# A graph network's edge stage: VectorE's work of a turn woven, offsets loaded for two groups, sums in two PSUM banks

## What was changed

In each slot VectorE now issues, four times in turn, one chain step, one addition and one one-hot. The wait for a chain step stands ahead of the next step instead of right behind the step. The chain spreads over seven slots of four steps instead of six. Additions run six slots behind instead of five, their offsets are loaded for two groups at once, and the combining matmuls write into two PSUM banks in turn and wait for the additions of two groups before. The semaphore `q_done` goes; GpSimd and the DMA queue wait for `links` instead.

```diff
@@ -1417,9 +1417,9 @@
         def edge_mlp():
             q_landed, put = ([sem(f"{n}{u}") for u in range(2)] for n in ("e_q", "e_put"))
             slots_in = [sem(f"e_slots_in{b}") for b in range(4)]
-            (table_in, attr_in, q_done, links, part1, part2, part3, rest1, rest2, t_ps, t_sb, ot_ps, ot_sb, read, z_ps, h1_sb,
+            (table_in, attr_in, links, part1, part2, part3, rest1, rest2, t_ps, t_sb, ot_ps, ot_sb, read, z_ps, h1_sb,
              z2_ps, m_sb, source, hot_sb, s_ps, added) = (
-                sem(f"e_{n}") for n in ("table_in", "attr_in", "q_done", "links", "part1", "part2", "part3", "rest1", "rest2",
+                sem(f"e_{n}") for n in ("table_in", "attr_in", "links", "part1", "part2", "part3", "rest1", "rest2",
                                         "t_ps", "t_sb", "ot_ps", "ot_sb", "read", "z_ps", "h1_sb", "z2_ps", "m_sb", "source",
                                         "hot_sb", "s_ps", "added"))
             LINKS = 4 + CE
@@ -1437,7 +1437,7 @@
             lane_i, lane_sq = xt[:, X1 + 16:X1 + 16 + CE].bitcast(i32), xt[:, X1 + 16 + CE:X1 + 16 + 2 * CE]
             assert X1 + 16 + 2 * CE <= NP
             ZP, Z2 = PS[0:2], PS[2:4]
-            TP, OTP, AP = PS[4][:, :].bitcast(bf16), PS[5], PS[6]
+            TP, OTP, AP = PS[4][:, :].bitcast(bf16), PS[5], PS[6:8]
             ALL = NGROUPS // BLOCK
             REST = NGROUPS - ALL * BLOCK
 
@@ -1478,7 +1478,7 @@
 
                     def turn(i, u, c, m, first, more):
                         if more:
-                            wait_counts(sp, (q_done, c + 1))
+                            wait_counts(sp, (links, (c + 1) * LINKS))
                             load_q(c + 2, u)
                         if m is not None:
                             wait_counts(sp, (put[0], i * (16 * CE) + u * (16 * CE)), (put[1], i * (16 * CE)))
@@ -1519,7 +1519,7 @@
                 @block.gpsimd
                 def _(pool):
                     def chunk(i, u, c, first):
-                        wait_counts(pool, (q_done, c + 1), (part3, c + 1))
+                        wait_counts(pool, (links, (c + 1) * LINKS), (part3, c + 1))
                         for k in range(CE):
                             nc.gpsimd.indirect_dma_start(slots, rows(put_at[:, u, k:k + 1]), RB[u][:, k, :], None)\
                                 .then_inc(put[u], 16)
@@ -1549,17 +1549,16 @@
                         dve.wait_ge(links, c * LINKS + 4)
                         nc.vector.tensor_tensor(RBH[v][:, :, at + 1], lane_sq, RBH[v][:, :, at], ALU.subtract)
 
-                    def extend(i, c, v, low, high):
-                        if low == 0:
+                    def extend(i, c, v, k):
+
+                        if k == 0:
                             dve.wait_ge(q_landed[v], i * 16 + 16)
-                        for k in range(low, high):
-                            before_k = RB[v][:, k - 1, 0:H] if k else (
-                                q_in[:, :] if isinstance(c, int) and c == 0 else RB[1 - v][:, CE - 1, 0:H])
-                            nc.vector.scalar_tensor_tensor(out=RB[v][:, k, 0:H], in0=before_k, scalar=same[:, ds(c * CE + k, 1)],
-                                                           in1=QD[v][:, k, :], op0=ALU.mult, op1=ALU.add).then_inc(links, 1)
-                            dve.wait_ge(links, c * LINKS + (k + 5))
-                        if high == CE:
-                            dve.sem_inc(q_done, 1)
+                            above = q_in[:, :] if isinstance(c, int) and c == 0 else RB[1 - v][:, CE - 1, 0:H]
+                        else:
+                            above = RB[v][:, k - 1, 0:H]
+                        dve.wait_ge(links, c * LINKS + (k + 4))
+                        nc.vector.scalar_tensor_tensor(out=RB[v][:, k, 0:H], in0=above, scalar=same[:, ds(c * CE + k, 1)],
+                                                       in1=QD[v][:, k, :], op0=ALU.mult, op1=ALU.add).then_inc(links, 1)
 
                     def remainder(c, v, a):
 
@@ -1572,48 +1571,70 @@
                         dve.wait_ge(slots_in[k % 4], m * 32 + (k // 4 * 16 + 16))
                         nc.vector.tensor_copy(lane_of[k % 4], SR[k % 4][:, :, S_COL]).then_inc(source, 1)
 
-                    def hot(m, k, early):
-                        dve.wait_ge(source, m * BLOCK + (k + 1))
-                        if not early:
-                            dve.wait_ge(s_ps, m * BLOCK + (k - 1))
-                        for j in range(GR):
-                            ins = nc.vector.tensor_scalar(hot_rows[k % 2][:, tile_cols(j)], next_bf, lane_of[k % 4][:, j:j + 1],
-                                                          None, ALU.is_equal)
-                        ins.then_inc(hot_sb, 1)
-
-                    def add(m, k, early):
-                        at = nc.values_load_multi_w_load_instructions(
-                            tile_row[:, ds((m * BLOCK + k) * GR, GR)], engines=[nc.vector.engine], min_val=0,
+                    def hot(m, k, early, j):
+                        if j == 0:
+                            dve.wait_ge(source, m * BLOCK + (k + 1))
+                            if not early:
+                                dve.wait_ge(s_ps, m * BLOCK + (k - 1))
+                        ins = nc.vector.tensor_scalar(hot_rows[k % 2][:, tile_cols(j)], next_bf, lane_of[k % 4][:, j:j + 1],
+                                                      None, ALU.is_equal)
+                        if j == GR - 1:
+                            ins.then_inc(hot_sb, 1)
+
+                    def bins(m, k, n):
+                        return nc.values_load_multi_w_load_instructions(
+                            tile_row[:, ds((m * BLOCK + k) * GR, n * GR)], engines=[nc.vector.engine], min_val=0,
                             max_val=NP - P)[1]
-                        dve.wait_ge(s_ps, m * BLOCK + (k + 1))
-                        for j in range(GR):
-                            if not (early and k == 0 and j == 0):
-                                dve.wait_ge(added, m * (BLOCK * GR) + (k * GR + j))
-                            nc.vector.tensor_tensor(agg[:, ds(at[j], P)], agg[:, ds(at[j], P)], AP[:, tile_cols(j)], ALU.add)\
-                                .then_inc(added, 1)
-
-                    steps = (1, lanes), (3, hot), (5, add)
-                    CHAIN = 6
+
+                    def add(m, k, early, j, at):
+                        if j == 0:
+                            dve.wait_ge(s_ps, m * BLOCK + (k + 1))
+                        if not (early and k == 0 and j == 0):
+                            dve.wait_ge(added, m * (BLOCK * GR) + (k * GR + j))
+                        nc.vector.tensor_tensor(agg[:, ds(at, P)], agg[:, ds(at, P)], AP[k % 2][:, tile_cols(j)], ALU.add)\
+                            .then_inc(added, 1)
+
+                    CHAIN = CE // GR
+                    ADD_LAG = 6
+
+                    def block_slots(m, first, count=BLOCK, last=False, i=None, c=None, v=None):
+
+
+
+                        def there(k):
+                            return m is not None and (k >= 0 or not first) and not (last and k >= REST)
+                        at = ()
+                        for s in range(count):
+                            if c is not None and s == 0:
+                                addresses(i, c, v)
+                            if c is not None and s in (1, 3):
+                                remainder(c, v, s // 2)
+                            if there(s - 1):
+                                lanes(m, s - 1, first and s - 1 < 2)
+                            k = s - ADD_LAG
+                            if there(k) and k % 2 == 0:
+                                at = bins(m, k, 2 if there(k + 1) else 1)
+                            for j in range(GR):
+                                if c is not None and s < CHAIN:
+                                    extend(i, c, v, s * GR + j)
+                                if there(k):
+                                    add(m, k, first and k < 2, j, at[k % 2 * GR + j])
+                                if there(s - 3):
+                                    hot(m, s - 3, first and s - 3 < 2, j)
 
                     def turn(i, u, c, m, first, more):
 
-                        v, half = 1 - u, i + u
-                        for s in range(BLOCK):
-                            if more:
-                                if s == 0:
-                                    addresses(half, c + 1, v)
-                                if s < CHAIN:
-                                    extend(half, c + 1, v, s * CE // CHAIN, (s + 1) * CE // CHAIN)
-                                if s in (1, 3):
-                                    remainder(c + 1, v, s // 2)
-                            if m is not None:
-                                lagged(m, s, first, steps)
+                        if more:
+                            block_slots(m, first, i=i + u, c=c + 1, v=1 - u)
```

(17 more changed lines are left out.)

## The program it belongs to

```python
def edge_layer(x, edge_index, edge_weight, edge_attr, ew1, eb1, ew2, eb2, nw1, nb1, nw2, nb2):
    row, col = (edge_index[0], edge_index[1])          # src, dst; dst is sorted
    d_raw = (edge_weight / 5.0)[:, None]
    edge_input = concatenate([x[row], x[col], edge_attr, d_raw], axis=-1)
    h = silu(edge_input @ ew1 + eb1)
    m_ij = silu(h @ ew2 + eb2)
    agg = segment_sum(m_ij, row, num_segments=x.shape[0])
    node_in = concatenate([x, agg], axis=-1)
    return x + silu(node_in @ nw1 + nb1) @ nw2 + nb2

x = layernorm(x + relational_sum(x, W, src, dst, edge_type))   # segment sums over dst
x = layernorm(x + mean_neighbours(x, edge_index))
x = layernorm(x + two_gcn_layers(x, edge_index, W1, b1, W2, b2))
x = layernorm(x + edge_layer(x, edge_index, edge_weight, edge_attr, ...))
```

## Where the time went without the edit

| what | value |
|---|---|
| median of 3 runs | 6891.31 us (6883.43 to 6891.47) |
| the profiled execution | 6873.12 us, its span 6870.6 us |
| TensorE (PE) busy | 4136.1 us, 60% |
| VectorE (DVE) busy | 4379.2 us, 64% |
| ScalarE (ACT) busy | 2310.7 us, 34% |
| GpSimd (POOL) busy | 3294.4 us, 48% |
| granted clock of TensorE, mean | 0.801 of full speed |

### Its profile

One profiled execution on the slowest core, in us unless ns is written; L12 is line 12 of the kernel. 1 busy time (PEld: TensorE's weight loads), 2 busy tenths in 40 slices (PEclk: granted clock), 3 DMA queues, 4 the chain that ended last, 5 costly groups with the idle time before them and its releaser, 6 DMA issues. The chain is left out here.

```text
span 6870.6 us, 138942 instructions
## 1 busy us (share of the span) xinstructions
PE 4136.1 (60%) x33555; PEld 3073.8 (45%) x33556; DVE 4379.2 (64%) x15105; ACT 2310.7 (34%) x4845; POOL 3294.4 (48%) x3285
## 2 busy tenths in 40 slices
PE   7634333443333328486860477777777777778997
PEld 2311111111111118486850366666666666666776
DVE  1667777776777749897962456555555555565444
ACT  2044333443344400000020344444444444444443
POOL 0577777777777730000006755555555555556000
PEclk6566666666666659797965799999999999999999
DMA  6286666666666628484813554444444444444222
GB/s 224 71 315 209 225 240 236 211 212 232 240 229 216 209 75 337 164 314 192 300 45 128 169 167 149 161 151 162 151 159 152 158 153 158 156 156 143 78 78 66
DMA packets 547671, 1235.16 MB, mean 180 GB/s; under 512 B 203028, under 2 KB 243853, under 8 KB 510078
## 3 DMA queue, kind: packets, MB, share of 16 engines
q1 hardware_dynamic: 258268, 621.42, 27.3%
q10 hardware_dynamic: 160290, 406.74, 15.8%
q0 software_dynamic: 128608, 202.58, 9.1%
HBM read 617.24 MB, written 626.78 MB: 181 GB/s over the span
## 5 line engine op out<-in xcount | busy, mean ns | idle before, releaser
L1524 POOL DMA_INDIRECT slots<-wide_buf,key_flat x1568 | 1540.1, 982 | 1148.0 <-DVEq L1562 629.2
L583 POOL DMA_INDIRECT wide_buf<-rel_table,get_rows x1568 | 1631.7, 1041 | 553.9 <-issue 532.7
L836 PE MATMUL PS<-xt 128*128 128x392 bf16 x2496 | 727.6, 413 | 1244.6 <-DVE xt L812 1217.1
L1592 DVE TENSOR_TENSOR cross<-cross,PS 128x128 f32 x2012 | 578.8, 288 | 717.6 <-issue 507.5
L1689 PE MATMUL PS<-xt 128*128 128x128 f32 x4024 | 613.7, 298 | 601.0 <-DVE cross L1592 599.7
L836 PEld LDWEIGHTS PS<-xt 128*128 128x128 bf16 x2496 | 203.5, 109 | 1675.7 <-DVE xt L812 1556.0
L1689 PEld LDWEIGHTS PS<-xt 128*128 128x128 f32 x4024 | 519.2, 202 | 666.9 <-DVE cross L1592 564.9
L812 DVE TENSOR_SCALAR xt<-lane,key_rel 128x392 bf16<-128x392 f16 x2496 | 815.5, 327 | 0.0
L1055 PE MATMUL PS<-xt,wide_buf 128*128 128x192 bf16 x7203 | 634.6, 252 | 262.5 <-DVE xt L1090 160.1
L1055 PEld LDWEIGHTS PS<-xt,wide_buf 128*128 128x128 bf16 x7203 | 621.3, 143 | 276.8 <-DVE xt L1090 161.6
L607 DVE TENSOR_TENSOR_SCAN wide_buf<-PS,wide_buf 128x56 f32<-128x56 f32 x1792 | 402.5, 306 | 443.8 <-DMA wide_buf<-rel_table,get_rows 443.8
(11 more groups left out here) (268 smaller groups left out, 5445.2 us busy)
## 6 DMA issues: line engine op xcount, KB each, us to landing
wide_buf<-counts SPq DMA_DIRECT2D x147, 1568.0 KB, 8.2
slots<-zeros ACTq DMA_DIRECT2D x28, 6656.0 KB
xt<-slots SPq DMA_DIRECT2D x503, 364.0 KB, 3.0
q_starts<-zeros ACTq DMA_DIRECT2D x28, 3584.0 KB
wide_buf<-q_starts SPq DMA_DIRECT2D x56, 1792.0 KB
counts<-node ACTq DMA_DIRECT2D x52, 1568.0 KB
sums<-wide_buf SPq DMA_DIRECT2D x28, 1792.0 KB, 10.0
rel_table<-wide_buf ACTq DMA_DIRECT2D x49, 512.0 KB, 2.6
```

Of the source, the lines that this page charges most:

```text
L583: nc.gpsimd.indirect_dma_start(G[u][:, k, :], None, table, rows(get_rows[:, u, k:k + 1]))\
L836: ins = nc.tensor.matmul(PS[b][:, 0:WC], place_hot[b][:, j, :], key_hot[b][:, j, :], start=j == 0, stop=j == WJ - 1)
L1524: nc.gpsimd.indirect_dma_start(slots, rows(put_at[:, u, k:k + 1]), RB[u][:, k, :], None)\
L1592: nc.vector.tensor_tensor(agg[:, ds(at[j], P)], agg[:, ds(at[j], P)], AP[:, tile_cols(j)], ALU.add)\
```

## Expected

VectorE's slots were taken to set the pace of the turns: 7 us less over 52 turns is 364 us, less 25 us for the loop's ends, plus 17 us in the tail, saves 355 us, giving 6,535 us, between 6,430 and 6,690.

## Timing with the edit

Faster: a run takes 5.7% less time than it did.

The changed kernel takes 6495.68 us (median of 4 runs, 6491.67 to 6501.69) against 6887.37 us before, measured beside it: ratio 0.9434, 95% interval 0.942 to 0.9448, or 392 us less. The profiled execution spans 6491.1 us; VectorE is busy 4100.7 us and TensorE 4093.2 us.

The account below looks back on a forecast made before the run.

Parts of the forecast that it names:

- What bounded the stretch: Edge stage while the chain runs: VectorE's slots, about 6.1 us with chain steps, set the pace, with TensorE busy 76%.
- Chain steps: VectorE's slots: woven, a step takes some 0.35 us instead of about 0.50; 28 steps save about 4 us a turn.
- Additions: VectorE's slots: an addition takes a busy 0.29 us instead of 0.39; 32 save about 3 us a turn.
- One-hots: VectorE's slots: one-hots running alone lose the overlap of four in 0.88 us, costing perhaps 1.5 us a turn.
- Offset loads: Ahead of each group's additions, 1.04 us of issue; half as many but longer loads save about 2 us a turn.
- The hand-over between the engines: VectorE and TensorE still wait for each other within a slot, keeping slots with an offset load near 5 us.
- The turn of 42 us: Eight groups while the chain runs: about 42 us instead of about 49, 7 us less over 52 turns, 364 us.
- the loop's ends: Turns around the loop's ends: 25 us kept back from the 364 us saved by shorter turns.
- The tail: The 87 groups after the chain is done: 0.2 us saved on each, about 17 us.
- The rival: Woven operations still wait about 0.15 us each, the hand-over spans twelve, a turn takes 53 us: 7,100 us; slower had chance 0.05.

## Review

### Why the prediction was right in size and sign, and which terms were off

**The main cause** of the 392 us is that VectorE's operations no longer wait for the signal of the operation right before them. A chain step, an addition and a one-hot took 0.50 + 0.37 + 0.20 = 1.07 us from start to start as they stood before; woven they take 0.66 us. With the waits put back behind chain steps and additions, and the woven order, the two banks and the wide loads kept, the kernel took 6976 us instead of 6496 (ratio to before 1.0124). With the weave alone, one bank and offsets loaded per group, it took 6437 us (0.9354). With the banks and the later additions alone it took 6890 us (1.0007).

- **What bounded the stretch: right.** The prediction said that VectorE's slots, not TensorE, set the pace of the turns. With the chain running, TensorE was busy 76% before and 86% after, with the same work, and its wait for the additions went from 11.2 to 4.6 us a turn (5.0 with the weave alone).
- **Chain steps, forecast to save 4 us a turn (0.50 to 0.35 us each): right mechanism, too small.** The price was set by an operation's duration, but the next one starts before that is over: 0.26 to 0.27 us after a chain step. 28 x (0.50 - 0.27) is about 6.5 us. With the chain's wait alone put back, the kernel lost 361 us of its gain, 6.9 us for each of the 52 turns.
- **Additions, forecast 3 us a turn (0.39 to 0.29 us): too small, mainly for the same reason.** Woven, the next operation starts 0.20 us after an addition. Before, the 0.39 us was the length of a row of four divided by four; the additions started 0.42 us apart, and the last was followed after 0.21 us, 0.37 us on average. So 32 x (0.37 - 0.20) is about 5.4 us. Their wait put back alone cost 238 us, 4.6 us a turn. The Trainium skill, "VectorE: DVE Perf Modes", section "The DRAIN you can't avoid", says that a following operation which is not held starts earlier; this trace agrees, with starts 0.20 us apart for operations of 0.28 us. The same section tells of eight `tensor_copy` that took the same time with a semaphore behind each and with one behind the last alone, and says that the semaphore costs nothing extra there. For the operations of this kernel the measurement says otherwise: the two waits took the triple from 0.66 to 1.02 us.
- **One-hots, forecast to lose 1.5 us a turn without their neighbours of the same kind: wrong.** They started 0.20 us apart before, in fours (0.88 us for four, of which the last one's duration is 0.28), and the next operation starts 0.20 us after one in the woven kernel. In these traces the overlap needed no neighbour of the same kind, only that nothing waited.
- **Offset loads, forecast to save 2 us a turn by being half as many: wrong, and of the other sign.** This step failed: it took most of a load's cost to be fixed. The load of eight offsets took 599 ns against 344 ns for four, and each offset has its own 183 ns register operation, so that a load left VectorE idle 2.46 us against 1.04 us. Idle time at loads rose from 8.1 to 10.7 us a turn. Of that, 0.8 us is the width's, since the woven kernel with one load per group idles 9.9 us; the other 1.8 us came with the woven order, and what in it makes them wasn't tried apart. With one load per group the changed kernel took 6426 us, 72 us less.
- **The hand-over between the engines, forecast to stay in spite of the second bank: right.** The additions moved a slot later with the bank, so the combining matmul still waits for additions of the same slot, and banks and lag alone moved nothing.
- **The turn of 42 us: measured 42.2 us, by errors that cancelled; that the size came out so near is luck.** The overlap gave about 12 us a turn (6.5 and 5.4) where 5.5 were forecast (4 + 3 - 1.5). The loads took 2.6 us of it back instead of giving 2. Two terms that stand nowhere in the forecast's turn (25 us in all were kept back for the loop's ends) took more: the gap at the loop's end, up from 3.7 us (82.4 us in 22 gaps) to 5.7 us (125.9 in 22), once in two turns, so 1 us a turn, and a new wait of VectorE for ScalarE's casts of 1.7 us a turn (78.1 us in 45.5 turns). That leaves 6.6 us, by this estimate, of the 7.0 us measured.
- **The tail, forecast 17 us: it gave 55 us** (489 to 434 us from the last chain step to the last addition), so this term was too small as well. TensorE is busy 99% from 6,200 to 6,400 us afterwards, where it was busy 92% in the tail before. The gain needs neither the hidden waits (436 us with both waits put back) nor the wide load or the second bank (433 us with the weave alone, 5938.9 to 6371.9 us), and banks and lag alone don't give it (493 us). What is left is the woven order: the load now stands ahead of the wait for TensorE instead of behind it, and one-hots and additions share one pass instead of two. These two weren't tried apart.

The forecast was 6,535 us, within 6,430 to 6,690; 6,495.68 us was measured. The rival, waits that stay and reach over twelve operations, gave 7,100 us; the nearest run to it, with both waits put back, took 6,976 us. So waits of that size exist, and they do cost such a time where they stand right behind an operation. In the woven kernel the chain step that is waited for lies three places back: 0.66 us pass between two of them, where a chain step and its signal took 0.50 us before the change.

### What to carry to other kernels

Where an engine runs a chain of short operations, each waiting for the one before, put independent work between them and the wait ahead of the next link instead of behind this one; price it by the distance between starts, not by durations. Count what a register load costs per value before making it wider. A second buffer brought nothing here, since the additions that free it were moved back by one slot with it.

### What the runs showed that was not expected

- Three different woven operations of 0.35, 0.28 and 0.28 us start every 0.66 us; one wait right behind an operation costs 0.13 us (addition) or 0.31 us (chain step) a triple. Before the change the profile showed only 0.15 us of idle ahead of a chain step, half of what the chain step's wait cost in the woven kernel: the overlap that a wait prevents isn't shown as idle time.
- VectorE idles at the end of each pass of the loop: 5.84 us in one pass, 5.7 us on average, 22 times from 4,060 to 5,980 us. About 7 us after the end of each gap, one of TensorE's 22 waits for an addition of over 4 us comes to its end; they take 5.7 to 6.7 us each. They sum to 137 us of the 207 us that TensorE still waits for additions, so most of what is left of that wait follows the loop's end. What fills the gap wasn't tried and stays open; in that pass VectorE's sequencer issues the loop's branch at 5022.43 us and has no further instruction in the profile before 5028.38 us.
